# Routed experts computed on gathered rows: 96 tiles of 256 rows in place of 32 dense experts

**Profile.** One profiled execution on the slowest core, in us unless ns is written; L12 is line 12 of the kernel. 1 busy time (PEld: TensorE's weight loads), 2 busy tenths in 40 slices (PEclk: granted clock), 3 DMA queues, 4 the chain that ended last, 5 costly groups with the idle time before them and its releaser, 6 DMA issues. The chain is left out here.

```text
span 2303.3 us, 31839 instructions
## 1 busy us (share of the span) xinstructions
PE 2075.5 (90%) x9028; PEld 1550.8 (67%) x9028; DVE 1558.9 (68%) x2670; ACT 1273.2 (55%) x2368; POOL 1158.7 (50%) x893
## 2 busy tenths in 40 slices
PE   5755389999999999999985999899999999999998
PEld 3322166666666666666654777778888878888886
DVE  4887498888888888888866555155555555555554
ACT  3443288778787787787854333244444444444442
POOL 1544387757776777677730333334444434444441
PEclk8766599999999999999996999999999999999999
DMA  8664553345335533533225221132233322332223
GB/s 273 233 242 179 217 218 128 116 165 189 135 111 174 185 128 109 176 139 109 83 73 203 93 92 41 36 116 84 85 89 91 91 74 90 91 91 91 88 84 147
DMA packets 135864, 296.99 MB, mean 129 GB/s; under 512 B 12352, under 2 KB 67648, under 8 KB 131344
## 3 DMA queue, kind: packets, MB, share of 16 engines
q1 hardware_dynamic: 135824, 296.52, 37.8%
HBM read 234.09 MB, written 62.39 MB: 129 GB/s over the span
## 5 line engine op out<-in xcount | busy, mean ns | idle before, releaser
L1632 POOL TENSOR_TENSOR rc<-rt,cwb 128x512 f32<-128x512 f32 x256 | 332.8, 1300 | 467.0 <-ACT rt L1610 464.3
L964 POOL TENSOR_TENSOR mam_s<-mam_s,hb 128x512 f32<-128x512 f32 x256 | 328.8, 1284 | 221.7 <-DVE hb L918 160.7
L1645 DVE TENSOR_TENSOR hf<-rc,rt 128x512 f32<-128x512 f32 x256 | 179.1, 700 | 264.7 <-POOL rc L1632 264.7
L956 POOL TENSOR_TENSOR hb<-mam_s,bcs 128x512 f32<-128x512 f32 x256 | 327.7, 1280 | 60.6 <-DMA mam_s<-s_mam 60.4
L913 DVE TENSOR_TENSOR_SCAN hps<-hps,hb 128x512 f32<-128x512 f32 x256 | 310.8, 1214 | 11.3 <-POOL hb L956 10.8
L1610 ACT ACTIVATE rt<-z 128x512 f32<-128x512 f32 x256 | 152.8, 597 | 296.3 <-PE z L37 249.7
L765 PE MATMUL ops<-pt_s,v_s 128*128 128x512 f32 x512 | 270.5, 610 | 16.1 <-DVE o_s L897 15.8
L889 DVE TENSOR_REDUCE nmax<-sps 128x1 f32<-128x512 f32 x256 | 177.0, 691 | 106.7 <-PE sps L37 101.9
L828 ACT ACTIVATE p_s<-sps,nmax 128x512 f32<-128x512 f32 x256 | 175.8, 687 | 124.9 <-DVE nmax L889 123.3
L1592 ACT CAST h_s<-hf 128x512 fp32r<-128x512 f32 x256 | 159.2, 622 | 111.1 <-DVE hf L1645 107.4
L853 ACT ACTIVATE hps<-mam_s,a_neg 128x512 f32<-128x512 f32 x256 | 177.3, 693 | 67.6 <-DVE hb L918 43.6
(11 more groups left out here) (244 smaller groups left out, 4519.9 us busy)
## 6 DMA issues: line engine op xcount, KB each, us to landing
wq_s<-s_wq SPq DMA_DIRECT2D x64, 512.0 KB, 3.3
bcs<-s_bc SPq DMA_DIRECT2D x64, 512.0 KB, 3.6
wo_s<-s_wo SPq DMA_DIRECT2D x32, 1024.0 KB, 5.7
w_nat<-in_L_ffn_w SPq DMA_DIRECT2D x128, 256.0 KB, 4.6
cwb<-s_cw SPq DMA_DIRECT2D x64, 512.0 KB, 4.4
s_wo<-wo_sp SPq DMA_DIRECT2D x4, 2048.0 KB, 7.4
s_xk<-xk SPq DMA_DIRECT2D x4, 2048.0 KB, 7.6
s_mam<-mam SPq DMA_DIRECT2D x16, 512.0 KB, 3.3
```

The costliest lines, as they stand in the source:

```text
L956: pool.tensor_tensor(hb[:, k % HB], mam_s[:, DTU, k % KT], bcs[:, n, 0], ALU.mult).then_inc(m_dbu, 1)
L964: pool.tensor_tensor(y, y, hb[:, k % HB], ALU.add).then_inc(m_add, 1)
L1632: pool.tensor_tensor(rc[:, n % 2], rt[:, n % 2], cwb[:, q, c * T:c * T + T], ALU.mult).then_inc(c_ok, 1)
L1645: dve.tensor_tensor(hf[:, n], rc[:, n % 2], rt[:, n % 2], ALU.mult).then_inc(h_ok, 1)
```

**Old kernel.**

- time, median of 3 runs: 2303.39 us (2299.72 to 2303.78)
- the profiled execution: its own time, its span: 2305.01 us, 2303.3 us
- TensorE busy (PE): 2075.5 us, 90%
- weight loads of TensorE (PEld): 1550.8 us, 67%
- VectorE (DVE): 1558.9 us, 68%
- ScalarE (ACT): 1273.2 us, 55%
- GpSimd (POOL): 1158.7 us, 50%
- transfers: 296.99 MB, mean 129 GB/s

**Reference program.**

```python
def _L0_ffn_ref(hidden_states, gate_w, gate_bias, fc1_w, fc2_w, w1, w2, shared_up_w, shared_down_w):
    H, LAT, INTER, E, G, TOPK_G, TOP_K = (512, 256, 256, 32, 4, 2, 8)
    ROUTED_SCALE = 2.5
    x = hidden_states.reshape(-1, H)                 # 2048 tokens
    scores = jax.nn.sigmoid(jnp.einsum('th,eh->te', x, gate_w))
    sb = scores + gate_bias
    grp = sb.reshape(T, G, E // G)
    group_scores = jax.lax.top_k(grp, 2)[0].sum(-1)
    _, gidx = jax.lax.top_k(group_scores, TOPK_G)
    gmask = jax.nn.one_hot(gidx, G, dtype=sb.dtype).sum(1)
    masked = jnp.where(gmask[:, :, None] > 0, grp, -jnp.inf).reshape(T, E)
    _, topi = jax.lax.top_k(masked, TOP_K)           # 8 of 32 experts for each token
    wsel = jnp.take_along_axis(scores, topi, axis=1)
    wsel = wsel / wsel.sum(-1, keepdims=True) * ROUTED_SCALE
    cw = jnp.zeros((T, E), jnp.float32).at[jnp.arange(T)[:, None], topi].add(wsel)
    x_lat = x @ fc1_w.T
    h = relu2(jnp.einsum('tl,eil->eti', x_lat, w1))
    h = h * cw.T[:, :, None]
    y_lat = jnp.einsum('eti,eli->tl', h, w2)
    routed = y_lat @ fc2_w.T
    shared = relu2(x @ shared_up_w.T) @ shared_down_w.T
    return (shared + routed).reshape(orig_shape)
```

**Change tried.** The expert stage computes a row only for the experts that the token was given to. In the attention stage 64 writes fill a table in memory with blank rows, 2048 for each expert, each of 260 values: 256 latent values, the token's number, its weight, and padding. In the gate stage the router also counts each token's place within its expert; GpSimd then scatters each token's row to eight places by 128 indirect transfers of 128 rows. The squares and low parts of the shared expert move from GpSimd to VectorE, and the loop over batches is unrolled. The new expert stage makes a table of 96 tiles (expert, first row) from the counts and loads for each tile the expert's weights and 256 rows. GpSimd adds each tile's weighted results by two indirect transfers with addition to one of two sums in memory, even tiles to one and odd tiles to the other; it starts a tile's additions when those of the tile two before have landed. Rows have eight buffers, results and second weights four. The output stage loads both sums, adds them on GpSimd and transposes them ahead of the last product.

```diff
+REGION, SLOTS, TILES, AHEAD = 2048, 256, 96, 8
+YROWS = 2048 + 2 * P
...
+                    if G == 0:
+                        sp.wait_ge(blank_ok, 5)
+                        sp.dma_start(scr.xs[B * H * 8 * P:].rearrange("(p r) f -> p (r f)", p=32), blank[0:32]).then_inc(blank_st, 16)
+                    sp.dma_start(scr.xs[G * 8 * P:(G + 1) * 8 * P].rearrange("(p r) f -> p (r f)", p=P), blank[:])\
+                        .then_inc(blank_st, 16)
...
+            pool.memset(blank[:], 0.0).then_inc(blank_ok, 1)
+            for q in range(4):
+                pool.wait_ge(blank_ok, q + 1)
+                rows = blank[q * 32:q * 32 + 32].rearrange("p (r f) -> p r f", f=ROW)[:, :, TOK].bitcast(I32)
+                pool.iota(rows, [[1, 8]], base=2048, channel_multiplier=8).then_inc(blank_ok, 1)
+            pool.wait_ge(blank_ok, 5)
...
-            with pool.Fori(0, B) as b:
-                for j in range(SJ + 1):
-                    if j < SJ:
-                        pool.wait_ge(r_ok, b * SJ + j + 1 + 2)
-                        pool.tensor_tensor(hr[:, j % 4], hr[:, j % 4], hr[:, j % 4], ALU.mult).then_inc(h_ok, 1)
-                    if j:
-                        i = j - 1
-                        pool.wait_ge(h_hi, b * SJ + i + 1)
-                        pool.tensor_tensor(s_t[:, LO, i], hr[:, i % 4], s_t[:, HI, i].bitcast(F32), ALU.subtract)\
-                            .then_inc(h_lo, 1)
+            for b in range(B):
+                q = b % 2
+                pool.wait_ge(f_hi, b * LT + LT)
+                pool.iota(xr[:, q, :, TOK].bitcast(I32), [[P, ST]], base=b * T, channel_multiplier=1).then_inc(tail_ok, 1)
+                tails += 1
+                pool.wait_ge(slot_ok, b + 1)
+                for k in range(TOPK):
+                    for s in range(ST):
+                        if b or k:
+                            pool.wait_ge(row_st[s], 16 * (b * TOPK + k))
+                        pool.tensor_copy(xr[:, q, s, CW:CW + 1], cw8[:, q, s, k:k + 1]).then_inc(tail_ok, 1)
+                        tails += 1
+                        pool.wait_ge(tail_ok, tails)
+                        pool.indirect_dma_start(scr.xs, bass.IndirectOffsetOnAxis(sidx[:, q, s, k:k + 1], 0),
+                                                xr[:, q, s], None).then_inc(row_st[s], 16)
+            for s in range(ST):
+                pool.wait_ge(row_st[s], 16 * B * TOPK)
...
+            def latent(g_, i):
                 act.wait_ge(f_ps, g_ * LT + i + 1)
-                act.copy(g.xl[:, HI, i, bass.ds(g_ * T, T)], dn[i % 2][:]).then_inc(f_hi, 1)
+                if g_ >= 2:
+                    for s in range(2 * i, 2 * i + 2):
+                        act.wait_ge(row_st[s], 16 * (g_ - 1) * TOPK)
+                act.copy(xr[:, g_ % 2, 2 * i:2 * i + 2, 0:L], dn[i % 2][:].rearrange("p (s l) -> p s l", l=L)).then_inc(f_hi, 1)
...
+            def square(g_, j):
+                dve.wait_ge(r_ok, g_ * SJ + j + 1 + 2)
+                dve.tensor_tensor(hr[:, j % 4], hr[:, j % 4], hr[:, j % 4], ALU.mult).then_inc(h_ok, 1)
+            def low(g_, j):
+                dve.wait_ge(h_hi, g_ * SJ + j + 1)
+                dve.tensor_tensor(s_t[:, LO, j], hr[:, j % 4], s_t[:, HI, j].bitcast(F32), ALU.subtract).then_inc(h_lo, 1)
...
+                dve.sem_inc(mk_ok, 1)
+                yield
+                step(dve.tensor_tensor(mc[:, 4], mc[:, 3], mk[:, 3], ALU.add))
+                dve.wait_ge(pos_ps, g_ + 1)
+                step(dve.tensor_tensor(key[:], pos[:, 0:ST * E].rearrange("p (s e) -> p s e", e=E),
+                                       first[:].unsqueeze(1).to_broadcast([P, ST, E]), ALU.add))
+                settled()
+                step(dve.tensor_tensor(key[:], key[:], mk[:], ALU.mult))
+                settled()
+                yield
+                for s in range(ST):
+                    step(dve.max(slot8[:, s], key[:, s]))
+                settled()
+                if g_ >= 2:
+                    for s in range(ST):
+                        dve.wait_ge(row_st[s], 16 * (g_ - 1) * TOPK)
+                step(dve.tensor_scalar(sidx[:, g_ % 2], slot8[:], -1.0, None, ALU.add))
+                for s in range(ST):
+                    step(dve.tensor_tensor(own[:, s], key[:, s].unsqueeze(1).to_broadcast([P, TOPK, E]),
+                                           slot8[:, s].unsqueeze(2).to_broadcast([P, TOPK, E]), ALU.is_equal))
+                settled()
+                yield
+                for s in range(ST):
+                    step(dve.tensor_tensor(own[:, s], own[:, s], cw[:, s].unsqueeze(1).to_broadcast([P, TOPK, E]), ALU.mult))
+                settled()
+                step(dve.tensor_reduce(cw8[:, g_ % 2], own[:], axis=AX_X, op=ALU.add))
+                settled()
+                dve.sem_inc(slot_ok, 1)
...
+class Tile:
+    def __init__(self, j, n, q):
+        self.j, self.n, self.q, self.f, self.r = j, n, q, q % 4, q % 2
+    def next(self):
+        return Tile(self.j + 1, self.n + (self.q + 1) // AHEAD, (self.q + 1) % AHEAD)
+    def back(self, k):
+        return Tile(self.j - k, self.n + (self.q - k) // AHEAD, (self.q - k) % AHEAD)
+def tiles(eng, body):
+    for q in range(AHEAD):
+        body(Tile(q, 0, q), q, False)
+    with eng.Fori(1, TILES // AHEAD - 1) as turn:
+        base = eng.snap(turn * AHEAD)
+        for q in range(AHEAD):
+            body(Tile(base + q, turn, q), AHEAD, False)
+    for q in range(AHEAD):
+        body(Tile(TILES - AHEAD + q, TILES // AHEAD - 1, q), AHEAD, q == AHEAD - 1)
+def every_tile(body):
+    for j in range(TILES):
+        body(Tile(j, j // AHEAD, j % AHEAD), j, j == TILES - 1)
...
+            def body(t, done, last):
+                e = sp.value_load(table[0:1, bass.ds(t.j, 1)], min_val=0, max_val=E - 1)
+                row = sp.value_load(table[0:1, bass.ds(t.j + TILES, 1)], min_val=0, max_val=E * REGION)
+                if t.j >= 4:
+                    sp.wait_ge(wt_ps, 2 * t.j - 6)
                 for m, w in ((0, w1), (1, w2)):
+                    sp.dma_start(w_nat[:, t.f, m], w[bass.ds(e, 1)].rearrange("o (a p) c -> p (o a) c", p=P))\
+                        .then_inc(w_in[t.f], 16)
+                if t.j >= AHEAD:
+                    sp.wait_ge(y_out, 2 * (t.j - AHEAD) + 6)
+                    sp.wait_ge(y_st[t.r], 32 * ((t.j - AHEAD) // 2 + 1))
+                sp.dma_start(x_nat[:, t.q], scr.xs[bass.ds(row, SLOTS)].rearrange("(c p) f -> p c f", p=P))\
+                    .then_inc(x_in[t.q], 16)
+            every_tile(body)
...
+            def turn(t):
+                pe.wait_ge(w_in[t.f], t.n * (32 * AHEAD // 4) + (t.q // 4 * 32 + 32))
                 for m in range(2):
+                    pe.wait_ge(w_lo, 2 * t.j + (m + 1))
                     for a in range(2):
                         for c in range(2):
+                            at = a * 2 * P + c * P
+                            last = pe.transpose(wps[m][:, at:at + P],
+                                                w_nat[:, t.f, m, c * 2 * P + a * P:c * 2 * P + a * P + P], ident[:])
                     last.then_inc(wt_ps, 1)
+                    if m == 0:
+                        pe.wait_ge(x_in[t.q], t.n * 16 + 16)
+                        pe.wait_ge(x_lo, t.j + 1)
+                        for l in range(LT):
+                            for c in range(C):
+                                at = l * SLOTS + c * P
+                                last = pe.transpose(xps[:, at:at + P], x_nat[:, t.q, c, l * P:l * P + P], ident[:])
+                        last.then_inc(x_ps, 1)
+            def up(t):
+                pe.wait_ge(w_lo, 2 * t.j + 3)
+                pe.wait_ge(x_lo, t.j + 2)
+                pe.wait_ge(h_ok, t.j + 1)
+                for i in range(IT):
+                    last = split_matmuls(pe, zps[t.r][:, i * SLOTS:i * SLOTS + SLOTS],
+                                         [(w1_s[:, t.r, HI, l * I + i * P:l * I + i * P + P],
+                                           w1_s[:, t.r, LO, l * I + i * P:l * I + i * P + P]) for l in range(LT)],
+                                         [(x_s[:, t.r, HI, l * SLOTS:l * SLOTS + SLOTS],
+                                           x_s[:, t.r, LO, l * SLOTS:l * SLOTS + SLOTS]) for l in range(LT)])
+                last.then_inc(z_ps, 1)
+            def down(t):
+                pe.wait_ge(hl_ok, t.j + 3)
+                pe.wait_ge(w_lo, 2 * t.j + 4)
+                pe.wait_ge(y_out, 2 * t.j + 2)
+                for c in range(C):
+                    last = split_matmuls(pe, yps[t.r][:, c * L:c * L + L],
+                                         [(h_s[:, t.r, HI, i * SLOTS + c * P:i * SLOTS + c * P + P],
+                                           h_s[:, t.r, LO, i * SLOTS + c * P:i * SLOTS + c * P + P]) for i in range(IT)],
+                                         [(w2_s[:, t.f, HI, i * L:i * L + L],
```

(254 more changed lines are left out.)

388 lines of the change are left out of this document (174 added, 214 removed).

**Outcome.** Change in run time: -11.0%.

The kernel with the change takes 2051.3 us (2046.53 to 2053.07, four runs), the one before 2303.59 us beside it: a ratio of 0.8903, interval 0.8883 to 0.8923. Its profiled execution took 2046.53 us, with a span of 2044.8 us. The two traces, cut at the same events, give the stretches in this table (us; each number is the difference of two start times in a trace).

The account below looks back on a forecast made before the run. The prediction took TensorE to bound the expert stage, 800 of 2303 us. It summed 2303 - 300 + 110 = 2113 us and predicted 2115 us, between 2010 and 2250, with a chance of 0.89 for faster.

Parts of the forecast that it names:

- 300 us gained in the expert stage: Expert stage: 96 tiles at 5.2 us, 500 us in all, in place of 800 us.
- 110 us given back: Outside the expert products: gate stage 30 us, scatter tail 45, blank rows 10, setup and longer output 25.
- the price of a tile: Expert stage: one tile of 256 rows, 24 products and 12 transposes, was estimated at 5.2 us.
- a fear that weights would no longer load in the shadow of products of 256 columns: Expert stage, TensorE: weight loads no longer hidden by short products may make a tile 5 or 6 us.
- sum by columns: Expert stage, TensorE: 24 products at 0.113 us plus 12 transposes at 0.131 us, 4.3 us a tile.
- TensorE bounds: Expert stage before the change: TensorE is busy for 781.43 of 800 us and the whole program waits for it.
- The round of 4.5 us: Expert stage, ScalarE: about 3.8 us of passes a tile plus a wait of some 0.69 us for a square.
- The rival: Expert stage: ordered scatter at 8 us a tile, 768 us, tail about 120, some 2350 us; chance of slower 0.09.
- Gate stage: VectorE takes over subtractions and squares, 64 x 0.69 = 44 us, and a longer router; 30 us of it shows.
- The scatter's tail: End of gate stage: GpSimd's last-batch indirect transfers, guessed at 1.5 us each, come when products are nearly done: 45 us.
- The blank rows in the attention stage: 64 writes of blank rows join a stage whose DMA share is 0.43: 10 us.
- Setup and output: The new expert stage's setup and the longer output stage: 25 us.

**Why the prediction was right, and which terms were off.**

The forecast was 2115 us, between 2010 and 2250: 300 us gained in the expert stage and 110 us given back. Measured were 2051.3 us for 2303.6: 357 us gained in that stage and 99 us given back around it.

**The main cause is the number of rows that the expert stage works on.** It fell from 65,536 row-expert pairs to 96 tiles of 256 rows, 24,576, and the stage from 770.9 to 413.7 us. With 64 tiles in place of 96 the kernel took 1907.5 us (one run) and its stage 276.5, 4.29 us for each tile left out, and 413.7 / 96 is 4.31: the stage is tiles times price. It did not fall in the ratio of the rows, 2.67, but by 1.86. By the trace that is because each tile transposes and splits its own weights and rows again: 1.3 us of TensorE for 12 transposes beside 2.9 us of products, and passes through ScalarE and VectorE. ScalarE's busy time in the stage fell only from 358 to 328 us, while TensorE's fell from 763 to 406.

**The mis-sized term was the price of a tile**: 5.2 us forecast, 4.31 measured, 85 us over 96 tiles; 29 us of that was taken back because the 300 us were counted from 800 us, edges included, where the stage had 770.9. The 5.2 came from a fear that weights would no longer load in the shadow of products of 256 columns. They do: such products begin 0.12 us apart, against 0.113 by columns alone. The forecast's own sum by columns, 4.3 us, was right, and it did not trust it.

**"TensorE bounds" was only half true after the change.** TensorE waits 0.2 us in the 405 us of the expert stage from 1575 to 1980 us, yet dropping a third of its products there left the time at 2049.4 us. By the traces GpSimd's ordered additions, with the waits for their landing, take 4.18 us a tile with all products and with two thirds of them, as much as TensorE's 4.2 us. Leaving out the weight loads after the first four tiles, half of what a tile moves, gave 8 us: GpSimd then waits for ScalarE's results (56.5 us in all, for 6.5) and no longer for landings (2.7 us, for 36.0), and TensorE's 4.2 us stay. Both cuts together gave 18 us and left ScalarE's round of 4.07 us a tile: rectifier, a wait of 0.75 us for VectorE's square, and five further passes, one of them in two halves. The three limits are within a few per cent of each other, so relieving one uncovers the next. That the limit behind TensorE is the additions, and not the bytes of the loads as such, is read from the traces; no run changed the additions alone. The round of 4.5 us that was forecast for ScalarE is this chain, somewhat dear: passes that follow each other start 0.48 us apart, where it counted 0.59 us for each.

**The rival came halfway, and only as a tie.** It was that ordered additions would take 8 us a tile to issue and land and set the pace, for some 2350 us (with the other terms as forecast, its stage of 768 us and its tail of 120 us add up to 2456). GpSimd spends 1.54 us on each of the two transfers and 0.30 us between them, 3.7 us a tile, and they land in 5.6 us at the median. Two tiles may be in flight, and yet GpSimd waited 36 us for landings: 4.18 us a tile in all, half of the 8 us, and level with TensorE.

**What was given back, term by term.**

- Gate stage, 30 us forecast, 30.5 measured: by luck, since the reason was another. The forecast blamed mainly the squares and low parts moved to VectorE. With those cut to one column in three of the four batches only 7 us went. What the trace shows in their place is TensorE waiting 19.4 us, in three batches, for a sum that VectorE does after the router:

```profile
PE dn L40 <- DVE xb L1378: 19.4, 3, 6.5
```

  In a batch the sums before and after the router start at 1440.50 and 1456.45 us, 16 us apart; in the kernel before they start at 1420.02 and 1428.01 us, 8 us apart, and TensorE does not wait for them. TensorE's idle time in the stretch grows from 6 to 26 us and its busy time from 226 to 236, while the granted clock falls from 1.00 to 0.93 (more below). That the router's length is the cause is read from the trace; no run shortened it.
- The scatter's tail, 45 us forecast, 28 measured. The gap between the last product and the first transpose of the experts grew by 35.1 us, from 7.2 to 42.3; GpSimd scatters for 28 us of it, and the other 14 are the change of stage (below). A transfer takes 0.98 us of GpSimd, 0.19 for the copy of a weight and 0.28 between: 1.45 us, where 1.5 was guessed. The price was right and the start was not: the last batch's transfers begin at 1508.07 us, right behind those of the batch before and 19 us ahead of the last product. With half of the scatters the kernel took 2020.0 us, and the gap was 14.1 us.
- The blank rows in the attention stage, 10 us forecast, 4.7 measured at most: the transfers' share rises from 0.43 to 0.62 there, and all that lies before the gate stage's first product is 4.7 us longer.
- Setup and output, 25 us forecast, 35 measured. Setup is 14 us from the last scatter to the first transpose, where the change of stage took 7.2 before. The stretch after the last expert product grew by 28.4 us: the last additions keep GpSimd until 1996 us, and the sums are loaded from 2003.55 us on, 20 us after that product.

**What to carry to other kernels.**

Price sparse work by the tile, with what each tile repeats (transposes, splits, loads), and not by the ratio of the rows. When an engine shows no idle time, add up the round of each other engine, with its waits on its own chain and for its own transfers, before cutting the first one's work: here a third of the products was worth nothing. A serial queue of small transfers that is hidden behind the batches comes into view after the last one, and it is priced by its issue on GpSimd.

**What the runs showed of the hardware.**

A short wait of TensorE cost more than itself here. After 6.5 us without work the granted clock was 0.61 in the next 8 us, near the lower level of 1.2 GHz (0.5), for 1.00 before, and 512-column products then started 0.43 us apart for 0.23:

```profile
1440.00:1450.00 10.00, 10.00 (x45) 8.03 (x44) 8.45 (x64) 0.00 (x0) 0.00 (x0) 1.00 0.08 29
1450.00:1457.00 7.00, 0.72 (x6) 0.49 (x4) 5.77 (x17) 0.00 (x0) 0.45 (x2) 0.71 0.00 0
1457.00:1465.00 8.00, 7.81 (x22) 6.18 (x23) 0.73 (x2) 0.00 (x0) 6.60 (x12) 0.61 0.42 149
```

An indirect transfer with addition of 128 rows of 1 KB costs GpSimd 1.54 us and lands in 5.6 us at the median (3.2 to 8.1), a plain one of 128 rows of 1040 bytes 0.98 us and 2.6 us (2.4 to 9.0). The Trainium skill ("DMA: Bandwidth & Descriptors", Anatomy of one DMA — SWDGE (gpsimd) path) fits a DMA on GpSimd's path as 2.0 us plus bytes / 436e3, which for 133,120 bytes is an estimate of 2.3 us. The plain scatter's 2.6 us lies near it; the additions, of nearly as many bytes, take over twice as long. Why stays open: with the weight loads left out after four tiles, at a share of the transfers of 0.76 for 1.05, the median was 6.1 us, and with a third of the products left out as well it was 4.0 us. No run made additions with the transfers otherwise at rest.
